# A norm's constant added inside the aggregation, and a router's exponential moved to POOL

### Which function is being tuned?

```python
def _layernorm(x, axis=-1, eps=1e-05):
    m = jnp.mean(x, axis=axis, keepdims=True)
    v = jnp.var(x, axis=axis, keepdims=True)
    return (x - m) / jnp.sqrt(v + eps)
...
    def _L1_ffn_ref(x, sg_w, su_w, sd_w, router_w, routing_bias, wg, wu, wd):
        ...
        shared = jax.nn.silu(xt @ sg_w.T) * (xt @ su_w.T) @ sd_w.T
        logits = xt @ router_w.T + routing_bias
        probs = jax.nn.sigmoid(logits)
        topk_p, topk_idx = jax.lax.top_k(probs, TOP_K)
        topk_p = topk_p / jnp.sum(topk_p, axis=-1, keepdims=True)
        ...
        g = jnp.einsum('th,eih->tei', xt, wg)
        u = jnp.einsum('th,eih->tei', xt, wu)
        h = jax.nn.silu(g) * u
        y = jnp.einsum('tei,ehi->teh', h, wd)
        routed = jnp.einsum('te,teh->th', w, y)
        return (shared + routed).reshape(orig_shape)
```

### Which lines change?

The statistics buffer gets a third record of three numbers beside the two that `bn_stats` writes: a count of 0, a mean of 0 and a sum of squares of 128 x 1e-5, so that the aggregation's variance comes out with the constant in it and the separate addition goes. POOL reads the variance from `mv`. The last router's exponential is computed on POOL as e to the power of the negated logits. The Silu table's load moves ahead in ScalarE's order, and the up products and Silu of the ninth expert (number 8) move from the round after to the round of the eighth.

```diff
@@ order()
     yield ("x1_back", 0)
     yield ("values", "x1", G4 - 1)
+    yield ("table", "Silu")
     yield ("x1_heads", 0)
...
     yield ("f1_exp",)
-    yield ("table", "Silu")
     for e in range(2):
         yield ("f1_up", e)
         yield ("f1_silu", e)
...
     for e in range(2, E + 3):
-        if e <= E:
-            yield ("f1_up", e)
-            yield ("f1_silu", e)
+        ups = () if e > E - 1 else (e, E) if e == E - 1 else (e,)
+        for u in ups:
+            yield ("f1_up", u)
+            yield ("f1_silu", u)
         yield ("f1_down", e - 2)
@@ buffers
-        st = sb("st", [P, QT, 6])
+        st = sb("st", [P, QT, 9])
...
-        ve = sb("ve", [P, QT])
...
+        euler = sb("euler", [P, 1])
@@ ScalarE
-            def f1_exp():
-                act.wait_ge(rt_in, QT + 1)
-                act.activation(le[:, :], lg[:, :], ACT.Exp, scale=-1.0).then_inc(rt_out, 1)
@@ POOL
+            pool.memset(euler[:, :], 2.718281828459045)
...
             def var(kind, q):
-                pool.tensor_tensor(rstd[:, q:q + 1], ve[:, q:q + 1], neghalf[:, :], ALU.pow).then_inc(rstd_new, 1)
+                pool.tensor_tensor(rstd[:, q:q + 1], mv[:, q, 1:2], neghalf[:, :], ALU.pow).then_inc(rstd_new, 1)
...
+            def f1_exp():
+                pool.wait_ge(rt_in, QT + 1)
+                pool.tensor_tensor(le[:, :], euler[:, :].to_broadcast([P, E]), lg[:, :], ALU.pow).then_inc(rt_out, 1)
@@ VectorE
             def a0_project():
                 dve.memset(plain[:, :], 1.0).then_inc(plain_new, 1)
+                mark(dve.memset(st[:, :, 6:8], 0.0))
+                mark(dve.memset(st[:, :, 8:9], D * EPS))
...
             def var(kind, q):
-                link(dve.bn_stats(st[:, q, :], src))
-                link(dve.bn_aggr(mv[:, q, :], st[:, q, :]))
-                dve.tensor_scalar(ve[:, q:q + 1], mv[:, q, 1:2], EPS, None, ALU.add).then_inc(var_new, 1)
+                link(dve.bn_stats(st[:, q, 0:6], src))
+                dve.bn_aggr(mv[:, q, :], st[:, q, :]).then_inc(var_new, 1)
...
             def var_both(kind):
                 mark(dve.bn_aggr(mv[:, 0, :], st[:, 0, :]))
-                link(dve.bn_aggr(mv[:, 1, :], st[:, 1, :]))
-                dve.tensor_scalar(ve[:, :], mv[:, :, 1], EPS, None, ALU.add).then_inc(var_new, 1)
+                dve.bn_aggr(mv[:, 1, :], st[:, 1, :]).then_inc(var_new, 1)
                 if kind == "d1_in":
+                    dve.wait_ge(var_new, VARS[(kind,)])
...
             def f1_logits():
                 i = banks.await_full(dve, "f1_r")
-                link(dve.tensor_tensor(lg[:, :], PS[:, i, 0:E], V["f1_rb"], ALU.add))
+                link(dve.scalar_tensor_tensor(out=lg[:, :], in0=PS[:, i, 0:E], scalar=-1.0, in1=V["f1_rb"], op0=ALU.mult,
+                                              op1=ALU.subtract))
```

More of the change, by code:

```diff
@@ L981, in _ @@
                     "d1_down": d1_down, "d1_gather": d1_gather, "d1_on_turn": d1_on_turn,
-                    "lambda": lambdas, "x1_context": x1_context, "f1_exp": f1_exp, "f1_silu": f1_silu,
+                    "lambda": lambdas, "x1_context": x1_context, "f1_silu": f1_silu,
                     "x0_turned": lambda q: tile_out(("x0_x", q), x0_xT[:, q, :]),
@@ L1053, in var @@
                 pool.wait_ge(var_new, VARS[(kind, q)])
-                pool.tensor_tensor(rstd[:, q:q + 1], ve[:, q:q + 1], neghalf[:, :], ALU.pow).then_inc(rstd_new, 1)
+                pool.tensor_tensor(rstd[:, q:q + 1], mv[:, q, 1:2], neghalf[:, :], ALU.pow).then_inc(rstd_new, 1)
             def var_both(kind):
                 pool.wait_ge(var_new, VARS[(kind,)])
-                pool.tensor_tensor(rstd[:, :], ve[:, :], neghalf[:, :].to_broadcast([P, QT]), ALU.pow).then_inc(rstd_new, 1)
+                pool.tensor_tensor(rstd[:, :], mv[:, :, 1], neghalf[:, :].to_broadcast([P, QT]), ALU.pow).then_inc(rstd_new, 1)
             def normed(kind, q):
@@ L1085, in _ @@
                     "d1_projected": d1_projected,
-                    "normed": normed, "normed_both": normed_both, "x1_context": x1_context, "x1_turn": x1_turn}
+                    "normed": normed, "normed_both": normed_both, "x1_context": x1_context, "x1_turn": x1_turn,
+                    "f1_exp": f1_exp}
             for name, *args in ORDER:
@@ L1249, in var_both @@
                     src = [PS[:, banks.await_full(dve, ("y", kind[:2], q)), 0:D] for q in range(QT)]
-                mark(dve.bn_stats(st[:, 0, :], src[0]))
-                link(dve.bn_stats(st[:, 1, :], src[1]))
+                mark(dve.bn_stats(st[:, 0, 0:6], src[0]))
+                link(dve.bn_stats(st[:, 1, 0:6], src[1]))
                 mark(dve.bn_aggr(mv[:, 0, :], st[:, 0, :]))
-                link(dve.bn_aggr(mv[:, 1, :], st[:, 1, :]))
-                dve.tensor_scalar(ve[:, :], mv[:, :, 1], EPS, None, ALU.add).then_inc(var_new, 1)
+                dve.bn_aggr(mv[:, 1, :], st[:, 1, :]).then_inc(var_new, 1)
                 if kind == "d1_in":
+                    dve.wait_ge(var_new, VARS[(kind,)])
                     for q in range(QT):
```

### What did one profiled run look like?

One profiled execution on the slowest core, in us unless ns is written; L12 is line 12 of the kernel. 1 busy time (PEld: TensorE's weight loads), 2 busy tenths in 40 slices (PEclk: granted clock), 3 DMA queues, 4 the chain that ended last, 5 costly groups with the idle time before them and its releaser, 6 DMA issues.

```text
span 196.4 us, 4350 instructions; the slowest of 8 cores (193.4 to 196.4 us)
## 1 busy us (share of the span) xinstructions
PE 171.0 (87%) x1596; PEld 128.2 (65%) x1596; DVE 119.2 (61%) x408; ACT 84.7 (43%) x207; POOL 45.0 (23%) x67
## 2 busy tenths in 40 slices
PE   7839997986899989898999999999789899678991
PEld 7628875865469988797755433334776566567991
DVE  0483799881767467565398768612266865443743
ACT  2164567875144941240402574567003655415220
POOL 8167097100200101288580000000031000010001
PEclk9996999999999999999999999999999999999998
DMA  4900746006940000000000000000000000000000
GB/s 138 258 7 3 258 172 224 2 3 220 324 194 3 2 0 0 3 3 0 2 3 0 0 5 0 0 3 2 0 0 0 3 0 2 3 0 3 0 0 13
DMA packets 1284, 9.11 MB, mean 46 GB/s; under 512 B 240, under 2 KB 496, under 8 KB 752
## 3 DMA queue, kind: packets, MB, share of 16 engines
q1 hardware_dynamic: 1264, 8.84, 13.5%
HBM read 8.77 MB, written 0.07 MB: 45 GB/s over the span
## 4 chain that ended last, share of the span: by engine, by line
PE 49%; DVE 15%; issue 15%; ACT 7%; POOL 7%; DMA 5%; SPq 0%; POOLq 0%; DVEq 0%; ACTq 0%
PE PS L508 40%; DMA of_third<-in_third 5%; PE PS L570 3%; POOL QB L1043 2%; PE PS L566 2%; ACT PR L883 2%; POOL QB L1048 2%; DVE PR L1157 1%; DVE QB L1296 1%; ACT PT L867 1%; DVE acc L1347 1%; PE PS L740 1%; PE PS L762 1%; PE PS L521 1%; DVE x_mx L1299 1%
## 5 line engine op out<-in xcount | busy, mean ns | idle before, releaser
L508 PE MATMUL PS<-of_second 128*128 128x128 f32 x202 | 26.9, 279 | 2.2 <-DVEq L1215 1.1
L508 PEld LDWEIGHTS PS<-of_second 128*128 128x128 f32 x202 | 24.3, 192 | 6.0 <-issue 2.4
L1054 POOL TENSOR_TENSOR rstd<-ve,neghalf 128x1 f32<-128x1 f32 x9 | 5.0, 555 | 82.5 <-DVE ve L1238 82.5
L1194 DVE TENSOR_REDUCE d_top<-PS 128x2 f32<-128x512 f32 x32 | 20.1, 685 | 5.5 <-PE PS L508 5.1
L508 PE MATMUL PS<-k_all,QB 128*128 128x256 f32 x64 | 17.7, 411 | 3.9 <-POOL QB L1034 3.1
L883 ACT ACTIVATE PR<-PR,least 128x256 f32<-128x256 f32 x32 | 16.0, 501 | 9.7 <-DVE least L1157 9.5
L508 PE MATMUL PS<-QB,d_k 32*128 32x512 f32 x64 | 19.2, 631 | 0.3 <-DVE d_top L1194 0.3
L508 PE MATMUL PS<-QB,d_qs 32*128 32x512 f32 x64 | 19.3, 630 | 0.0
L508 PEld LDWEIGHTS PS<-k_all,QB 128*128 128x128 f32 x64 | 11.9, 203 | 6.2 <-POOL QB L1034 3.5
L946 ACT ACTIVATE PR<-PS 128x512 f32<-128x512 f32 x16 | 9.1, 597 | 14.8 <-PE PS L508 14.6
L867 ACT COPY PT<-PS 128x512 f32<-128x512 f32 (+1 forms) x24 | 13.0, 540 | 4.8 <-PE PS L570 3.2
(11 more groups left out here) (209 smaller groups left out, 325.9 us busy)
## 6 DMA issues: line engine op xcount, KB each, us to landing
of_sixth<-in_sixth SPq DMA_DIRECT2D x1, 3456.0 KB, 14.3
of_fourth<-in_fourth SPq DMA_DIRECT2D x1, 2056.0 KB, 9.9
of_fifth<-in_fifth SPq DMA_DIRECT2D x1, 1057.0 KB, 4.8
of_third<-in_third SPq DMA_DIRECT2D x1, 1025.0 KB, 9.7
of_first<-in_first SPq DMA_DIRECT2D x1, 586.0 KB, 5.1
of_second<-in_second SPq DMA_DIRECT2D x1, 320.0 KB, 6.5
d_w<-in_fifth SPq DMA_DIRECT2D x16, 4.0 KB
out<-X SPq DMA_DIRECT2D x1, 64.0 KB, 1.6
```

The costliest lines, as they stand in the source:

```text
L508: return pe.matmul(o, l, r, start=start, stop=stop, skip_group_check=True)
L1054: pool.tensor_tensor(rstd[:, q:q + 1], ve[:, q:q + 1], neghalf[:, :], ALU.pow).then_inc(rstd_new, 1)
L1194: dve.tensor_reduce(d1_top[:, g % 2, qt, :, at:at + 1].rearrange("p j w -> p (j w)"), PS[:, k, :].rearrange("p (j t) -> p j t", j=2), AX.X ...
```

### How fast was the old version?

| what | value |
|---|---|
| time, median of 3 runs | 197.89 us (197.76 to 197.91) |
| time of the profiled execution | 198.22 us |
| its span on the slowest core | 196.4 us (cores 193.4 to 196.4) |
| TensorE busy | 171.0 us, 87% |
| VectorE busy | 119.2 us, 61% |
| ScalarE busy | 84.7 us, 43% |
| POOL busy | 45.0 us, 23% |
| granted TensorE clock, mean of the cores | 0.985 to 0.999 |
| powers on POOL for the norms | 9 of one column (5.0 us), 2 of two (1.4 us) |

### Did it help?

Run time stayed within half a per cent, down by 0.49%.

The kernel after takes 197.11 us against 198.13 us before, medians of 22 executions each; the ratio is 0.9951, 95% interval 0.993 to 0.9972, so the change saves about 0.97 us (0.0049 x 198.13; between 0.55 and 1.39). In the profiled execution of the kernel after (198.42 us) two cores, 3 and 5, ran for some stretches at a lower granted clock; its rows are therefore read from core 0, whose span is 193.4 us at a granted clock of 1.000.

A forecast was written before the change was run, and what follows sets the result against it. Limits: a serial VectorE-POOL chain in the norms; in the last stage the router's chain, then TensorE. Sum: -1.0 (norms) - 0.05 (norm before last router) - 0.2 (up products) + 0.68 (router) = -0.57, about 197.3 us, range 196.5 to 198.0.

The forecast's parts named there:

- the norms: Both d1 norms, the last one and three middle ones: 0.2 us each, 1.2 us in all, taken as 1.0.
- slack: In the six counted norms: unseen spare time, for which 1.2 us gained was cut to 1.0.
- the norm before the last router: Ahead of the last stage: gains only about 0.05 us, as filler products end just before its normed tile is ready.
- VectorE or the power: In three middle norms: one of these two holds TensorE, so each norm counts in full at 0.2 us.
- The fillers: Ten products before the last router, ending at 177.56 and not shortened, leave that norm about 0.05 us to gain.
- The router: Last stage: eight-column power takes about 1.6 us against 0.21, choice ends 1.4 later, first hidden product loses 0.68.
- the prediction's other case: Router power costs 0.3 us a column, middle norms covered: 0.6 gained, 1.9 lost, 199.2 us; chance of slower 0.09.
- The table load: Silu table's load on ScalarE, moved ahead: falls into idle time; frees the Silu, but the product then waits for the choice.
- The tail: Before the last down products: ninth expert's up products, moved ahead, close TensorE's 0.21 us wait, gaining 0.2 us.

### Why was the prediction right, and which of its sizes was off?

The forecast was 197.3 us, 0.57 below the 197.89 that three executions of the kernel before had given, in a range of 196.5 to 198.0; measured were 197.11 and a gain of 0.97 (0.55 to 1.39). Direction and range hold; the gain was put too small.

**The main cause.** The change is faster because the constant is no instruction of its own any more: in eight of the eleven norms the time from the statistics to the scaling fell by 0.17 to 0.22 us. The norms' part put in alone gave 196.67 us against 198.08, ratio 0.9931 (0.991 to 0.9951), about 1.4 us; from the first norm's statistics to the last scaling it took 1.44 us away. POOL's power of eight columns gives 0.73 us of it back: with the exponential alone returned to ScalarE, and the table load with it, the stretch from the last power but one to the last fell from 17.24 to 16.51 us. The moved up products add 0.2: alone they cut that stretch from 16.88 to 16.69. The table load's new place costs 0.02. Net, -1.44 + 0.73 - 0.19 + 0.02 = -0.88, and from the first statistics to the last scaling the traces show 156.24 us before and 155.34 after, 0.90 less.

**The term of the sum that was mis-sized** is the norms: six norms at 0.2 us, discounted to 1.0 for slack, and 0.05 for the norm before the last router, 1.05 in all; measured were 1.44. The size of one was right (0.17 to 0.22). The number was not, as eight norms gave it in full, and the one before the router is among them (0.17, forecast 0.05). The slack was real but lay elsewhere than in the norms counted: three norms gave nothing. In the inner norm of the second cross attention, what uses the power waits for a product of TensorE (the power ends at 171.82, its user begins at 172.18). In the first norm's second tile the scaling stands behind attention work in VectorE's queue (2.10 us from the statistics to the scaling, before and after). In the second tile's norm of layer 0's expert stage the aggregation is done at 88.15 and the power begins at 89.01, since POOL still masks the next attention's queries.

Nor did all eight gain by an earlier power; the prediction allowed for that ("VectorE or the power") without saying where. In two of them, the first norm's first tile (0.22 us) and the second norm's second tile (0.20), the scaling begins 3.88 and 2.11 us after the power's start, far behind its end: VectorE has other work queued between. There the removed instruction gave its time to VectorE's queue and not to the chain through POOL. In the other six (0.17 to 0.19) the scaling waits for the power.

**The fillers didn't hold the norm before the last router.** The prediction took the end of the row of ten filler products, 2.40 us long, for a floor under the next transpose, so that 0.05 us were left to gain. Core 2 before:

```profile
175.06 2.31 PEld L508 LDWEIGHTS PS<-of_second 128*128 128x128 f32 x20
...
177.24 0.35 DVE L1242 TENSOR_SCALAR X<-y,mv,rstd 128x128 f32<-128x128 f32 x1 [0.67 <-POOL rstd L1054]
177.64 0.14 PEld L521 LDWEIGHTS PS<-of_second,X 128*128 128x128 f32 x1 [0.27 <-DVE X L1242]
```

In the kernel after, the row of products ends by its numbers at 174.38 (171.98 + 2.40), and the transpose's weight load begins at 174.28, before that end and 0.40 us after the scaling of the tile began, as before (177.24 to 177.64). The row to go by is that of the weight loads: it ended 0.27 us ahead of the transpose's load before (177.37) and 0.10 ahead of it after (171.87 + 2.31 = 174.18). So the whole 0.17 came through.

**The router: right.** Forecast were 1.6 us for eight columns, from 0.56 for one and 0.69 to 0.73 for two, and 0.68 lost; measured 1.65 and 0.73. The estimate left out the hop to POOL: from the logits' start to the exponential's were 0.26 us to ScalarE (178.83 to 179.09) and are 0.31 to POOL (175.47 to 175.78). The mechanism was right as well: the Silu was done 1.8 us ahead of the hidden product, which stood behind the choice in VectorE's queue. With the two first hidden products put ahead of the choice, and the same 1.65 us power, the stretch to the last power fell from 17.24 to 16.21 us, below even the 16.51 with the exponential on ScalarE and the choice ahead. In the prediction's other case, 0.3 us a column, the loss of 1.9 us doesn't come out of its own working: 0.56 + 7 x 0.3 - 0.21 = 2.45 us later, less the 0.76 by which the choice could come later at no cost (181.22 - 180.41, less 0.05 to the product), are 1.7, and the time about 199.0 instead of 199.2.

**The table load: all but free, as forecast.** It took 1.28 us from 169.23 on in core 0, between a copy and a cast that waited for VectorE; the stretch of the inner norm that holds the cast shows 0.02 us for it (2.00 to 2.02 from that norm's power to the next; 2.00 where the load was left in its old place). The Trainium skill's page ScalarE: Activation LUTs, section "Table sets: the hidden batching unit", says that cheap functions such as copy stand in every set. The trace agrees: a cast and two copies run between that load and the first expert's Silu, with no further load. The section "What ACT_TABLE_LOAD costs" of the same page gives 1,283 ns for the load and about 1,380 more for a drain. The first number is that of the trace; the second doesn't show, as the next activation begins 1.30 us after the load's start (169.23 to 170.53), and the measurement decides.

**The tail: right in size, half right in mechanism.** The moved up products gave the 0.2 us forecast, but did not close the wait that they were counted against. The last down products' weight load waits 0.20 us where it waited 0.40, because the last hidden product, whose Silu is ready earlier, now follows the weighing of the sixth expert on VectorE.

### What carries over to other kernels?

In a chain of small instructions that cross engines, the removal of one of 0.15 us was worth 0.17 to 0.19 us here, its time and its hop, wherever the end of the chain was waited for; where the engine's own queue was the limit it was worth 0.20 to 0.22. Before counting norms, look at each for what starts its last step: three of eleven gave nothing. Before a slow engine is blamed or an operation is moved to it, look at what is queued behind the consumer of its result: here the order of two steps on VectorE decided whether a stage with the same 1.65 us power took 17.24 or 16.21 us. Where a program repeats a marker on every core, the stretches between markers tell apart effects of 0.05 us that the device time, with intervals of 0.4 us to each side, doesn't; the markers should be steps that the path goes through, as an early power that nobody waits for moves a gain into the wrong stretch.

### What did the runs show of the hardware?

A power on POOL goes by the column: 0.55 us for one, 0.71 for two and 1.65 for eight, that is about 0.157 us for each further column, and no cheaper for eight at once. An addition of 128 columns on the same engine took 0.46 us (the start of the kernel after, core 0). What sets the slowest core is alike before and after the change: in both profiled executions the two slowest cores had a mean granted clock of 0.72 (between its two levels, 2.4 and 1.2 GHz) in the stretch from 14 to 20 us, where the six others had 1.00, and there they fell behind. The first power came 30.5 to 31.5 us after VectorE first wrote `q_neg` (the first stage's queries) on them and 28.2 to 29.0 on the others. Which cores they are changed from run to run (2 and 4 before, 3 and 5 after). Core 3 of the kernel after, the first four windows:

```profile
0.00:8.00 8.00, 6.42 (x48) 5.57 (x48) 0.48 (x4) 1.49 (x2) 5.24 (x13) 1.00 0.66 162
8.00:14.00 6.00, 2.95 (x13) 2.32 (x14) 5.17 (x23) 2.55 (x9) 2.81 (x7) 1.00 0.30 113
14.00:20.00 6.00, 6.00 (x33) 5.20 (x33) 3.02 (x12) 3.25 (x10) 4.38 (x5) 0.72 0.01 3
20.00:26.00 6.00, 5.89 (x95) 5.00 (x95) 5.56 (x27) 3.94 (x14) 1.68 (x1) 1.00 0.92 328
```

The columns are the window and its length, the busy time of PE, PEld, DVE, ACT and POOL with their instructions, the granted clock, the DMA's share and its GB/s. In the window of 0.72 TensorE was busy all the time; in the window ahead of it, for 2.95 of 6.00 us, against 3.55 on core 0, where the clock stayed at 1.00. Why the clock fell on one and not on the other was not tried.
